# Audio tower on one core: logits two pieces later, splits between reciprocals, first rows from contiguous copies, unread matmuls in four of TensorE's waits

## Chip, cores, metric

The kernel runs on one core of a Trainium2 chip. The metric is the device time of one execution in microseconds (us), the median of several runs.

## What is computed

Cut to what matters here (batch 64, input rows of 10240 samples):

```python
h = relu(cnorm(conv(x, conv0_w, stride 5)))      # 1 -> 128 channels, T = 2048
h = relu(cnorm(conv(h, conv1_w, stride 4)))      # T = 512
h = relu(cnorm(conv(h, conv2_w, stride 2)))      # T = 256
h = relu(cnorm(conv(h, conv3_w, stride 2)))      # T = 128
f = h.transpose(0, 2, 1)                         # features of 64 clips
z = gelu(f @ mlp_w1 + mlp_b1)                    # 128 -> 512
z = gelu(z @ mlp_w2 + mlp_b2)                    # 512 -> 512
imp = sigmoid(z @ mlp_w3 + mlp_b3) + 1e-5        # one logit per clip and time
imp = imp / sum(imp) * 64; cs = cumsum(imp)
pooled = weights_from(cs) @ f                    # 128 -> 64 times
h = relu(cnorm(pooled))
h = h + attention(layernorm(h)); h = h + experts(layernorm(h))
```

cnorm is a normalisation over the channels with the sample variance: a reciprocal, a square root and a product for each position.

## The kernel before

All engines run one program each, written out by hand; what waits for what is set by counting semaphores. TensorE is PE, VectorE DVE, ScalarE ACT, GpSimd POOL, SyncE SP.

**Start.** The 64 clips are taken in four sets of 16. For a set, x lies in `xs` (128 partitions, 256 positions of stride 5 each). The variance of conv0's output is worked out from x itself in eight steps: PE transposes (L1004), ACT moves the result to `XT0` (`turned_out`, L621), PE multiplies (L1016), DVE reduces (`quadratic`, L783, L786, L789). Then `inverse` adds epsilon and takes the reciprocal (L807, L809), `roots` the square root (L631). Eleven rows follow, one for each of ten taps and one for the bias: `scale(m)` multiplies a phase of `xs`, which is read with a step of five numbers, by `rstd0`, read with a step of four (L801; L803 for the last row), ACT rounds the product (`high`, L627), DVE takes the remainder (`low`, L819), and SP stores both parts to HBM as soon as `low` is done (`store`, L483, 256 KB). When all rows have landed SP loads the first two clips back (L506), and conv0 (L1037) of the first clip starts. PE has no work between its last variance step and that load.

**Groups.** A step g works on four clips: conv1 of group g (L1055), conv2 of g-1 and conv3 of g-2 (L1080), with conv0 of the next clips between. The variances of a group go through `variances` (PE, L1105), `inverse_variances` (DVE: L956, then four reciprocals of 128 columns, L960), `batch_roots` (ACT, L684, which needs another activation table than gelu does, and so one table load before it and one behind), a store and broadcasting loads by SP (L488, L497), and then `normalise` (DVE, L862), `relu` (ACT, L675) and `split` (L881, L883).

**MLP.** Four clips are a group i (16 groups, `importance_mlp`). A group has eight pieces, numbered j = 0 to 7, in the order

```python
MLP_ORDER = ((2, 0), (1, 0), (1, 1), (2, 1), (1, 2), (1, 3), (2, 2), (2, 3))
```

A piece (2, k) is a block of the second layer of group i, 12 matmuls (L1472) on `A`, and a piece (1, k) a block of the first layer of group i+1, 3 matmuls on the split features (`Fp` or `wc`). Each piece ends with a gelu on ACT (L1375), and PE may begin a piece only when the gelu of the third piece before it is done (three banks). DVE follows in the order of the pieces: `split_z` for a first-layer piece (L1418, L1420), `weigh` for a second-layer piece (L1427, L1430: times `w3`, summed over k), and at the end of a group `split_f(i + 2)` (L1408, L1410), on which PE's piece (1, 0) of group i+1 waits. `logits(e)` (PE, L1485) sums four groups' weighed rows over the channels, after piece j = 2 of groups 4, 8 and 12. These four rows of `weigh` are then free, and DVE's first `weigh` of that group waits for this.

The MLP begins while the last convolutions run: `pull(ahead_steps, n)` takes n further pieces of it at places written by hand. LAST (18) is the last step g; in it only the variances of the last conv3 tile are left, beside MLP pieces of groups 2 and 3. PE's counterpart is in `convolutions.tensor`.

**Tail.** `pool_attend_experts` works in rounds k of two groups: the front part (pooling), attention ("first", "second") and the experts, each a round apart. Round 0 comes right behind the MLP, round 8 (ROUNDS) has only the experts of groups 14 and 15: `turn_normed` (L1860), `hidden0` (L1914), two `hidden` layers (L1924), `outputs` (L1932), each with ACT's work between.

## Time and profile before

| | us |
|---|---|
| median of 3 runs | 1086.29 |
| lowest and highest | 1086.01, 1090.44 |
| profiled execution, its own time | 1088.19 |
| its span | 1086.4 |
| TensorE busy in it | 1014.5 (93%) |
| VectorE busy | 776.9 (72%) |
| ScalarE busy | 608.8 (56%) |
| GpSimd busy | 330.5 (30%) |
| mean granted TensorE clock | 0.978 |

The terms of a sum come from the span; the profiled execution's own time lies 1.8 us above its span and 1.9 us above the median. Rows name an engine, a line, the tile written and the tiles read; the figures in square brackets are the time for which the engine stood idle just before, and what ended it. PEclk is the granted clock of TensorE as a share of 2.4 GHz: 0.50 is 1.2 GHz.

### The profile page before, as it was taken

To read this page: it belongs to the slowest core of one execution; us is meant where nothing else is said; L and a number is where in the kernel's file an instruction comes from. 1 tells how busy PE (TensorE), PEld (TensorE's weight loads), DVE (VectorE), ACT (ScalarE), POOL (GpSimd) and SP (SyncE) were. 2 spreads that over 40 slices of the span, in tenths; PEclk is the share of its full clock that TensorE was granted. 3 is DMA by queue.
4 is the path that set the end of the run, shared out by engine and by line. 5 is a ranking of instruction groups with operands and counts; after the bars stand their busy time and mean duration, and the time that the engine had idled before them with its cause. 6 is when DMAs were issued, how large, how long until landed. Compare 5 with 4: busy or idle time off the path is not lost.

```text
span 1086.4 us, 15985 instructions
## 1 busy us (share of the span) xinstructions
PE 1014.5 (93%) x5004; PEld 793.4 (73%) x5004; DVE 776.9 (72%) x1717; ACT 608.8 (56%) x1147; POOL 330.5 (30%) x753
## 2 busy tenths in 40 slices
PE   6499999999999999999999998889999999799998
PEld 5378777777767877776777785666877677578887
DVE  6857777687786777777666778765556676799982
ACT  2345667566576566666656666643344333476765
POOL 1112344223343222333322230104002413387831
PEclk9699999999999999999999999999999999899998
DMA  2612245313425322435332321120000000122322
GB/s 68 171 31 70 74 124 152 80 41 99 111 87 151 98 51 70 128 111 144 95 84 53 87 79 50 50 94 18 1 1 1 1 2 1 55 60 70 85 74 55
DMA packets 62417, 77.98 MB, mean 72 GB/s; under 512 B 16201, under 2 KB 44716, under 8 KB 59836
## 3 DMA queue, kind: packets, MB, share of 16 engines
q1 hardware_dynamic: 57084, 60.10, 19.3%
q0 software_dynamic: 4960, 16.77, 6.2%
q8 instruction: 40, 0.66, 0.3%
q14 instruction: 45, 0.37, 0.1%
q10 hardware_dynamic: 288, 0.08, 0.0%
HBM read 54.51 MB, written 13.93 MB: 63 GB/s over the span
## 4 chain that ended last, share of the span: by engine, by line
PE 57%; DVE 20%; issue 7%; DMA 7%; ACT 6%; POOL 2%; SPq 1%; DVEq 0%; ACTq 0%; POOLq 0%
PE bank L1055 22%; PE bank L1472 15%; PE bank L1080 5%; DMA RB<-roots 5%; PE bank L1037 3%; DVE N L862 3%; DVE A L881 2%; PE bank L1105 2%; PE bank L1924 2%; DVE A L852 2%; DVE iv L960 2%; DVE ps L801 1%; PE bank L1016 1%; DVE st L1708 1%; DVE A L883 1%
## 5 line engine op out<-in xcount | busy, mean ns | idle before, releaser
L1055 PE MATMUL bank<-A,wc 128*128 128x512 f32 x1536 | 406.9, 399 | 1.9 <-DVE A L852 1.9
L1055 PEld LDWEIGHTS bank<-A,wc 128*128 128x128 f32 x1536 | 286.1, 189 | 79.1 <-issue 15.1
L852 DVE SCALAR_TENSOR_TENSOR A<-bank,A 128x512 fp32r<-128x512 f32 x256 | 170.9, 683 | 117.1 <-ACT A L643 115.2
L643 ACT ACTIVATE A<-bank 128x512 fp32r<-128x512 f32 x256 | 148.7, 598 | 92.5 <-PE bank L1037 89.5
L1472 PE MATMUL bank<-A,R 128*128 128x512 f32 x768 | 184.9, 395 | 5.8 <-ACT Y L1375 4.1
L1472 PEld LDWEIGHTS bank<-A,R 128*128 128x128 f32 x768 | 144.3, 189 | 44.3 <-ACT Y L1375 6.2
L1080 PE MATMUL bank<-A,wc 128*128 128x512 f32 x576 | 153.8, 402 | 14.9 <-DVE A L883 14.9
L1080 PEld LDWEIGHTS bank<-A,wc 128*128 128x128 f32 x576 | 106.0, 188 | 49.2 <-DVE A L883 25.7
L1037 PE MATMUL bank<-R,W 128*128 128x512 f32 x256 | 101.1, 399 | 20.8 <-DMA R<-scratch 20.8
L654 ACT ACTIVATE Y<-bank,bc 128x512 f32<-128x512 f32 x112 | 76.9, 686 | 71.9 <-PE bank L1055 49.5
L1375 ACT ACTIVATE Y<-bank,cols 128x512 f32<-128x512 f32 x64 | 43.9, 688 | 121.0 <-PE bank L1472 121.0
L558 POOL DMA_DIRECT2D R<-scratch x62 | 33.1, 533 | 254.9 <-PE bank L1037 243.9
L675 ACT ACTIVATE AF<-N,cols 128x512 f32<-128x512 f32 x96 | 79.5, 853 | 35.4 <-DVE N L862 35.1
L580 POOL CAST A<-A 128x2 fp32r<-128x2 f32 (+1 forms) x96 | 34.7, 362 | 177.2 <-DVE A L883 175.1
L862 DVE TENSOR_TENSOR N<-RB,Y 128x512 f32<-128x512 f32 x112 | 74.9, 685 | 16.7 <-DMA RB<-roots 16.3
L656 ACT ACTIVATE sq<-bank,bc 128x512 f32<-128x512 f32 x112 | 76.6, 684 | 0.0
L1430 DVE SCALAR_TENSOR_TENSOR raw<-Y,cols,raw 128x512 f32<-128x512 f32 x48 | 38.3, 799 | 50.9 <-ACT Y L1375 50.7
L1601 POOL TENSOR_TENSOR sd<-sd,power 128x4 f32<-128x4 f32 (+1 forms) x48 | 46.0, 958 | 89.3 <-DVE sd L1715 89.3
L1037 PEld LDWEIGHTS bank<-R,W 128*128 128x128 f32 x256 | 48.8, 191 | 32.0 <-issue 20.9
L883 DVE TENSOR_TENSOR A<-AF,A 128x512 fp32r<-128x512 f32 x96 | 66.8, 696 | 3.3
L960 DVE RECIPROCAL iv<-vs 128x128 f32<-128x128 f32 x72 | 64.8, 928 | 0.6
L569 POOL CAST A<-A 128x2 fp32r<-128x2 f32 x256 | 47.1, 234 | 45.5 <-issue 38.1
(162 smaller groups left out, 1323.0 us busy)
## 6 DMA issues: line engine op xcount, KB each, us to landing
RB<-roots SPq DMA_DIRECT2D x112, 256.0 KB, 4.1
scratch<-S SPq DMA_DIRECT2D x44, 256.0 KB, 2.5
R<-scratch POOLq DMA_DIRECT2D x62, 176.0 KB, 3.4
GW<-wx SPq DMA_DIRECT2D x64, 129.0 KB, 2.2
R<-scratch POOLq DMA_DIRECT2D x62, 88.0 KB, 3.7
xs<-in_xpad SPq DMA_DIRECT2D x4, 642.5 KB, 6.6
wx<-in_wr SPq DMA_DIRECT2D x1, 2064.0 KB
out<-O SPq DMA_DIRECT2D x16, 128.0 KB, 2.0
```

The lines of the kernel that those rows point to most:

```text
L643: nc.scalar.activation(A0[:, slot, 0, r, 1:T1 + 1], P0[r][:, :], ACT.Relu).then_inc(h0_high, 1)
L654: nc.scalar.activation(sums_of(par, tile), src[:, :], ACT.Identity, bias=bias)
L656: nc.scalar.activation(squares_of(par, tile), src[:, :], ACT.Square, bias=bias).then_inc(y_done, 1)
L675: nc.scalar.activation(dst, src, ACT.Relu, scale=cols[:, CG + level - 1:CG + level], bias=cols[:, CN + level - 1:CN + level]).then_inc(rel ...
L852: nc.vector.scalar_tensor_tensor(A0[:, slot, 1, r, 1:T1 + 1], P0[r][:, :], 0.0, A0[:, slot, 0, r, 1:T1 + 1].bitcast(F32), ALU.max, ALU.sub ...
L862: nc.vector.tensor_tensor(N[:, slot, :], RB[:, at % NWIDE, :], sums_of(1 - par, tile), ALU.mult)\
L883: nc.vector.tensor_tensor(lo, src, hi.bitcast(F32), ALU.subtract).then_inc(al_done, 1)
L960: nc.vector.reciprocal(iv[:, c], vs[:, c]).then_inc(iv_done, 1)
L1037: nc.tensor.matmul(P0[r][:, :], W0[:, :], R[:, slot, :].rearrange("p (e r q) -> p r e q", e=CHUNKS, r=4)[:, r], start=True, stop=True)\
L1055: mm = nc.tensor.matmul(conv_bank(g, s)[:, :], wc1[:, w, tap, :], A0[:, s % 2, x, r, o:o + T1], start=(n == 0), stop=(n == 23))
L1080: mm = nc.tensor.matmul(dst[:, :], wc23[:, wp, first + tap, :], buf[:, x, psi, cl, o:o + w], start=(n == 0), stop=(n == 11))
L1472: mm = nc.tensor.matmul(bank[z_bank(n)][:, :], lhs, rhs, start=(kc == 0 and at == 0), stop=(kc == depth - 1 and at == 2))
```

## The change

1. First rows: ACT copies each of the ten phases of `xs` to a contiguous tile `xd` between its `turned_out` steps; the reciprocal and the root of the first set are done in two halves, the root written to `rd` in the order of the rows; `scale_apart` multiplies contiguous tiles. Sets 1 to 3 stay as they were.
2. Unread matmuls at the start: 128x512, of zeros (`W1` set to zero at the start), into bank 7, which nobody reads: two behind each of the rows 5 to 10, and 17 behind the last row.
3. LAST: DVE takes one MLP piece between every two of the four reciprocals, and none behind them; ACT takes a fourth gelu ahead of `batch_roots` and one fewer behind it.
4. MLP: `split_f(i + 2)` right behind the split of piece (1, 3); `logits` two pieces later on PE and one on ACT; in groups 4, 8 and 12 the first two `weigh` moved behind `split_f`.
5. Tail: three unread matmuls of 128x256 in round 0 ahead of `turn_probs`, three ahead of `attend`, and two at the start of round 8.

```diff
         def roots(group):
-            act.wait_ge(inv_ready, group + 1)
+            act.wait_ge(inv_ready, group)
...
+        def taken_apart(k):
+            nc.scalar.activation(xd[:, k].rearrange("p (r q) -> p r q", r=4), phases(k), ACT.Copy).then_inc(s.apart, 1)
+
+        def root_half(h):
+            act.wait_ge(s.inv_half, h + 1)
+            q = slice(h * CH // 8, (h + 1) * CH // 8)
+            ins = nc.scalar.activation(rd[:, :].rearrange("p (r q) -> p r q", r=4)[:, :, q],
+                                       var0[:, :].rearrange("p (q r) -> p r q", r=4)[:, :, q], ACT.Sqrt)
+            if h:
+                ins.then_inc(rstd_ready, 1)
+
+        act.wait_ge(x_in, 16)
         for j in range(NSTEP):
             turned_out(j)
-        roots(0)
+            if j:
+                taken_apart(j - 1)
+        for k in range(NSTEP - 1, K0):
+            taken_apart(k)
+        for h in range(2):
+            root_half(h)
...
-                pull(ahead_steps, 3)
+                pull(ahead_steps, 3 if g < LAST else 4)
                 batch_roots(g)
...
-                order = [gelu_ahead] * 3 + relus
+                order = [gelu_ahead] * 2 + relus
...
+        nc.vector.memset(W1[:, 0, :].bitcast(F32), 0.0).then_inc(s.idle_set, 1)
...
-        pull(inverse(0), 2)
+        def inverse_half(h):
+            cols_of = slice(h * CH // 2, (h + 1) * CH // 2)
+            nc.vector.reciprocal(var0[:, cols_of], rstd0[:, cols_of]).then_inc(s.inv_half, 1)
+
+        def scale_apart(m):
...
+                nc.vector.tensor_tensor(ps[:, m % 3, :], xd[:, m], rd[:, :], ALU.mult).then_inc(scaled, 1)
+            else:
+                nc.vector.tensor_copy(ps[:, m % 3, :], rd[:, :]).then_inc(scaled, 1)
...
+            if g == LAST:
+                for _ in range(4):
+                    pull(ahead_steps, 1)
+                    pull(between, 1)
             pull(between, 5)
...
-                pull(ahead_steps, 6 if g < LAST else 3)
+                pull(ahead_steps, 6 if g < LAST else 0)
...
+        def unread(n):
+            for _ in range(n):
+                nc.tensor.matmul(bank[7][:, :], W1[:, 0, 0:P], W1[:, 0, :], start=True, stop=True)
+
+        pe.wait_ge(s.idle_set, 1)
+        for m in range(UNREAD_FROM, NTAP):
+            pe.wait_ge(high_ready, m + 1)
+            unread(UNREAD_ROW)
+        pe.wait_ge(low_ready, NTAP)
+        unread(UNREAD_LOAD)
...
+UNREAD_FROM, UNREAD_ROW, UNREAD_LOAD = 5, 2, 17
...
-                if j == 4 and i and i % SUMS == 0:
+                if j == 5 and i and i % SUMS == 0:
                     logits(i // SUMS - 1)
...
+                elif (i and i % SUMS == 0) and k < 2:
+                    pass
                 else:
+                    if (i and i % SUMS == 0) and k == 2:
+                        weigh(i, 0)
+                        weigh(i, 1)
                     weigh(i, k)
...
-                if j + 1 == len(mlp_order(i)) and i + 2 < NG:
+                if (layer, k) == (1, KC - 1) and i + 2 < NG:
                     split_f(i + 2)
...
-                        if j == 2 and i and i % SUMS == 0:
+                        if j == 4 and i and i % SUMS == 0:
                             logits(i // SUMS - 1)
...
+                nc.tensor.matmul(bank[7 if k == 0 else 4][:, 0:2 * P], ident[:, :], F[:, 0:2 * P], start=True, stop=True)
...
+            if k == ROUNDS:
+                unread(2)
             for q in groups(k, "experts"):
                 turn_normed(1, expert_bank, q)
...
+            if k == 0:
+                unread(3)
             for q in groups(k, "second"):
                 turn_probs(q)
...
+            if k == 0:
+                unread(3)
             for q in groups(k, "second"):
                 attend(q)
```

The first place is DVE's order in LAST (`vs` and `iv` are the variances and their reciprocals, `raw` the weighed rows, `A<-sq` the splits of the first layer's output, `N` the last normalisation). Before:

```order
L956 TENSOR_SCALAR vs<-bank 128x512
L960 RECIPROCAL iv<-vs 128x128 x4
L1427 TENSOR_SCALAR raw<-Y,cols 128x512
L1418 CAST A<-sq 128x512
L1420 TENSOR_TENSOR A<-sq,A 128x512
L1418 CAST A<-sq 128x512
L1420 TENSOR_TENSOR A<-sq,A 128x512
L862 TENSOR_TENSOR N<-RB,Y 128x512
L1430 SCALAR_TENSOR_TENSOR raw<-Y,cols,raw 128x512
```

and now:

```order
L1484 TENSOR_SCALAR raw<-Y,cols 128x512
L1001 TENSOR_SCALAR vs<-bank 128x512
L1005 RECIPROCAL iv<-vs 128x128
L1475 CAST A<-sq 128x512
L1477 TENSOR_TENSOR A<-sq,A 128x512
L1005 RECIPROCAL iv<-vs 128x128
L1475 CAST A<-sq 128x512
L1477 TENSOR_TENSOR A<-sq,A 128x512
L1005 RECIPROCAL iv<-vs 128x128
L1487 SCALAR_TENSOR_TENSOR raw<-Y,cols,raw 128x512
L1005 RECIPROCAL iv<-vs 128x128
L903 TENSOR_TENSOR N<-RB,Y 128x512
```

Two splits and a `weigh` now stand between the first and the last reciprocal; the two splits of the next pieces stand behind `N`, as before.

The second place is DVE's order at the end of MLP group 3 (`wc` is the split of the features of group 5). Before:

```order
L1418 CAST A<-sq 128x512
L1420 TENSOR_TENSOR A<-sq,A 128x512
L1430 SCALAR_TENSOR_TENSOR raw<-Y,cols,raw 128x512 x2
L1408 CAST wc<-F 128x512
L1410 TENSOR_TENSOR wc<-F,wc 128x512
```

and now:

```order
L1475 CAST A<-sq 128x512
L1477 TENSOR_TENSOR A<-sq,A 128x512
L1465 CAST wc<-F 128x512
L1467 TENSOR_TENSOR wc<-F,wc 128x512
L1487 SCALAR_TENSOR_TENSOR raw<-Y,cols,raw 128x512 x2
```

The feature split has moved ahead of two `weigh`, and these wait for the gelus of the group's last two pieces.

## Rows read from the trace of the kernel before

**Rows 1.** The chain that ended last, 20 to 60 us: start, us, what.

```profile
26.46 0.33 DVE S L819
26.79 0.59 DVE ps L801
...
35.42 2.47 DMA scratch<-S
...
38.42 3.70 DMA R<-scratch
```

**Rows 2.** Who waited for whom, TensorE, 0 to 60 us: in total, times, longest.

```profile
PE bank L1037 <- DMA R<-scratch: 20.8, 1, 20.8
```

**Rows 3.** Windows: start:end, us, busy by engine (count), granted clock, DMA share, GB/s.

```profile
26.80:35.40 8.60, 0.00 (x0) 0.00 (x0) 8.45 (x20) 3.86 (x10) 0.00 (x0) 0.50 0.76 255
44.00:46.00 2.00, 1.71 (x4) 1.16 (x4) 2.00 (x4) 1.36 (x4) 1.12 (x2) 0.50 0.56 129
```

**Rows 4.** Timeline, 690 to 727 us: start, us, engine, line, work [idle before].

```profile
692.78 1.67 PE L1472 MATMUL bank<-Fp,W 128*128 128x512 f32 x6 [1.37 <-DVE Fp L1410]
713.99 3.39 DVE L960 RECIPROCAL iv<-vs 128x128 f32<-128x128 f32 x4
718.06 1.28 ACT L1375 ACT_TABLE_LOAD   x1
720.10 5.73 PE L1472 MATMUL bank<-A,R 128*128 128x512 f32 x24 [2.56 <-ACT Y L1375]
723.29 0.69 DVE L862 TENSOR_TENSOR N<-RB,Y 128x512 f32<-128x512 f32 x1 [3.48 <-DMA RB<-roots]
726.83 3.03 PE L1472 MATMUL bank<-A,R 128*128 128x512 f32 x12 [1.00 <-DVE A L1420]
```

**Rows 5.** Timeline, the feature split of group 5 and what follows it.

```profile
736.99 1.10 DVE L1420 TENSOR_TENSOR A<-sq,A 128x512 fp32r<-128x512 f32 x1
742.39 1.43 DVE L1408 CAST wc<-F 128x512 fp32r<-128x512 f32 x1
745.47 2.67 PE L1472 MATMUL bank<-wc,W 128*128 128x512 f32 x6 [1.81 <-DVE wc L1410]
```

**Rows 6.** Timeline, the same TensorE pieces of group 8.

```profile
803.76 1.66 PE L1472 MATMUL bank<-wc,W 128*128 128x512 f32 x6
```

**Rows 7.** Timeline, the end of group 10.

```profile
845.16 2.58 DVE L1430 SCALAR_TENSOR_TENSOR raw<-Y,cols,raw 128x512 f32<-128x512 f32 x2
850.11 1.69 PE L1472 MATMUL bank<-Fp,W 128*128 128x512 f32 x6 [1.78 <-DVE Fp L1410]
```

**Rows 8.** Windows in three waits and behind them, columns as in rows 3.

```profile
717.50:720.10 2.60, 0.04 (x2) 0.01 (x1) 2.24 (x5) 2.57 (x4) 0.00 (x0) 1.00 0.02 6
...
746.00:749.00 3.00, 3.00 (x14) 1.23 (x12) 0.00 (x0) 1.38 (x2) 2.76 (x3) 0.50 0.00 0
852.00:855.00 3.00, 3.00 (x8) 2.30 (x7) 2.93 (x4) 0.52 (x1) 2.32 (x4) 0.50 0.00 0
1071.00:1080.00 9.00, 8.60 (x34) 7.34 (x34) 0.00 (x0) 4.11 (x12) 0.00 (x0) 0.50 0.06 13
```

**Rows 9.** Timeline of TensorE, the experts of rounds 7 and 8.

```profile
1058.18 1.73 PE L1914 MATMUL bank<-XT,wi 64*128 64x256 f32 x8 [0.25 <-ACT XT L1633]
...
1061.10 2.05 PE L1924 MATMUL bank<-HF,GW 128*128 128x128 f32 x16
...
1070.07 1.11 PE L1860 MATMUL bank<-ident,Xa 128*128 128x128 f32 x4 [0.88 <-DVE Xa L1776]
1071.23 2.92 PE L1914 MATMUL bank<-XT,wi 64*128 64x256 f32 x8
1074.51 6.59 PE L1924 MATMUL bank<-HF,GW 128*128 128x128 f32 x32 [0.35 <-ACT HF L1660]
```

**Rows 10.** Waits of TensorE in 928 to 966 us, columns as in rows 2.

```profile
PE bank L1896 <- ACT PR L1648: 2.7, 4, 1.7
```

**Rows 11.** A window over rounds 0 and 1, columns as in rows 3.

```profile
940.00:966.00 26.00, 23.40 (x160) 18.97 (x159) 23.80 (x116) 16.28 (x47) 17.69 (x22) 0.87 0.23 68
```

More of the change, by code:

```diff
@@ L150 @@
         ("prod", [P, 2, STEP_T * K0], F32), ("red", [P, 2, STEP_T], F32), ("var0", [P, CH], F32), ("rstd0", [P, CH], F32))
+FRONT = (("xd", [P, K0, CH], F32), ("rd", [P, CH], F32))
 SET_ROWS = (("S", [P, SR, 2, CH], F32R), ("ps", [P, 3, CH], F32))
@@ L190, in buffers @@
     with ExitStack() as at:
-        skip(at, "gap3", FIRST_FREE * GS * T3 * 4)
+        lay(at, FRONT)
+        skip(at, "gap3", FIRST_FREE * GS * T3 * 4 - row_bytes(FRONT))
         lay(at, SETS)
@@ L297, in __init__ @@
         self.one_set = sem("one_set")
+        self.idle_set = sem("idle_set")
         self.tail_loaded = sem("tail_in")
@@ L308, in __init__ @@
         self.ones_set = sem("ones_set")
+        self.apart = sem("apart")
+        self.inv_half = sem("inv_half")
         self.ident_in = sem("ident_in")
@@ L407, in convolutions @@
     ps, S, wraw, wmean, w0, w0k, w0m, w0t, w0p = sb["ps"], sb["S"], sb["wraw"], sb["wmean"], sb["w0"], sb["w0k"], sb["w0m"], sb["w0t"], sb["w0p"]
-    part0, S0 = sb["part0"], sb["S0"]
+    part0, S0, xd, rd = sb["part0"], sb["S0"], sb["xd"], sb["rd"]
     x_in, c0_in, w_in, const_in, ones_set = s.x_in, s.c0_in, s.w_in, s.const_in, s.ones_set
@@ L819, in low @@
             nc.vector.tensor_tensor(at[:, 1, :], ps[:, m % 3, :], at[:, 0, :].bitcast(F32), ALU.subtract).then_inc(low_ready, 1)
-        pull(inverse(0), 2)
+        def inverse_half(h):
+            cols_of = slice(h * CH // 2, (h + 1) * CH // 2)
+            nc.vector.reciprocal(var0[:, cols_of], rstd0[:, cols_of]).then_inc(s.inv_half, 1)
+        def scale_apart(m):
+            if m == 0:
+                dve.wait_ge(rstd_ready, 1)
+            if m >= 3:
+                dve.wait_ge(low_ready, m - 2)
+            if m < K0:
+                dve.wait_ge(s.apart, m + 1)
+                nc.vector.tensor_tensor(ps[:, m % 3, :], xd[:, m], rd[:, :], ALU.mult).then_inc(scaled, 1)
+            else:
+                nc.vector.tensor_copy(ps[:, m % 3, :], rd[:, :]).then_inc(scaled, 1)
+        dve.wait_ge(var_ready, NSTEP)
+        chain(nc.vector.tensor_scalar(rstd0[:, :], var0[:, :], 1.0 / (P - 1), EPS, ALU.mult, ALU.add))
+        for h in range(2):
+            inverse_half(h)
         for m in range(NTAP + 1):
             if m < NTAP:
-                scale(m)
+                scale_apart(m)
             if m:
@@ L1934, in outputs, with unread @@
             mm.then_inc(out_done, 1)
+        def unread(n):
+            for _ in range(n):
+                nc.tensor.matmul(bank[7 if k == 0 else 4][:, 0:2 * P], ident[:, :], F[:, 0:2 * P], start=True, stop=True)
         pe.wait_ge(tail_loaded, 16 * TAIL_LOADS)
```

## The prediction

> **What bounds the kernel now.** The table gives TensorE 93% of the span, so I looked for the places where it is not fed, not for the busiest lines. I read the chain of waits first. For 20 to 42 us it runs through VectorE's eleven first rows, the last store and the load of the first clips [rows 1]; TensorE stands idle for 20.8 us until that load lands [rows 2], and when it starts its clock is at the lower level, 1.2 GHz, which the window of 44 to 46 us still shows [rows 3]. From 46 to 640 us TensorE is nearly full and the change touches nothing. Then I read the timeline of 690 to 930 us for the idle times printed with TensorE's instructions: 1.37, 2.56 and 1.00 us around LAST [rows 4], 1.81 us before piece (1, 0) of group 4 [rows 5], 1.78 us before that of group 11 [rows 7]. Last the windows: behind the 1.81 and the 1.78 us the clock is 0.50, behind 2.56 us it is 1.00, and from 1071 to 1080 us it is 0.50 with TensorE almost always busy [rows 8].
>
> **First rows.** A row costs VectorE 0.59 us for the strided product and 0.33 us for the remainder [rows 1]. The contiguous product has the shape and the operands of the remainder, so I price it at 0.33: 0.26 us less. Eight rows in the steady pattern and the first two products give 10 x 0.26 = 2.6 us, and the halved reciprocal, half of whose root now lies beside it, 0.2 us: 2.8 us if VectorE sets the pace. The stores may set it. In 26.8 to 35.4 us the DMA engines are 76% busy at 255 GB/s [rows 3], so 262 kB take 262 / (255 / 0.76) = 0.78 us at full share, more than the new 0.66 us a row. With ten store times behind the first, 7.8 us instead of 9.2, only 1.4 us are gained there and 0.3 at the first row: 1.7 us. I take 2.0, near the stores' end. SP issues one store a row and no more than before; ScalarE's ten copies stand between its steps and in its wait for the reciprocal, where it has nothing else. The price of reading with a step of five numbers on ScalarE no row shows; if it were twice a plain copy's the last copies would cost 0.1 to 0.5 us, which is in the range.
>
> At this place a table is loaded for the root, now behind the copies. The one load that my rows show took 1.28 us and the gelu followed at once [rows 4], so it ends before half of the reciprocal is done. The Trainium skill (ScalarE: Activation LUTs, "What ACT_TABLE_LOAD costs") counts a drain besides, about 2.66 us in all for a switch. By that page of the Trainium skill the root would start some 0.6 us later and this term would be 1.4 instead of 2.0.
>
> **Unread matmuls at the start.** 29 of them fill TensorE's wait from row 5 on. At full clock 24 such matmuls take 5.73 us, the last one's end included [rows 4], 0.23 each in the stream, so about 0.45 each at 1.2 GHz, so even if the first 12 and three more run slow, 15 x 0.45 + 14 x 0.23 = 10 us, from about 29.5 to 39.5 us. The load lands 20.8 us behind the last variance step today, at 42.1, and with the rows 2.0 earlier at 40.1. They end in time, by little. If the clock is then up, conv0's first four matmuls and conv1's first few, busy from 42.2 to 46 us at half speed, gain 1.0 us on the path (ScalarE and VectorE between them keep their times). Bounds 0 and 1.3. I take 1.0.
>
> **LAST.** This is the part I expect to lose. Today the last reciprocal ends at 713.99 + 3.39 = 717.38 and `N` starts 5.91 us later, when the roots have gone through HBM [rows 4]. Behind the start of `N`, one `weigh` and two splits bring TensorE to 726.83, 3.54 us in all; without `N`'s 0.69 that `weigh` with two splits is 2.85 us. The change puts just such a set between the reciprocals, so the last one, the root, its store, its loads and `N` come 2.85 us later, at 726.1; behind it stand `N` and two splits, some 2.8 us. TensorE's piece (2, 0) of group 3 then starts at 728.9 instead of 726.83: 2.1 us lost, although the 2.56 us wait before (2, 2) goes. It does not go for good: ScalarE does the gelus of (1, 2) and (1, 3) behind the late root and the second table load, so (2, 3) waits instead, and between its end and 728.9 TensorE stands idle for some 3 us. A wait of 1.81 us cost the clock [rows 5, 8], one of 2.56 did not; after 3 us I expect it to fall. The price is what it was there: 3.0 us at half speed in the window, 1.5 us of work lost, with the edges 1.6. LAST: 3.7 us lost, bounds 0 and 5.5.
>
> **MLP.** `split_f` in front of two `weigh`. For group 5 it could start when the split at 736.99 ends, 738.1, and even at today's slowed pace, 3.1 us from 742.39 to TensorE's start, it would end at 741.2, while TensorE asks for it at 743.66 [rows 5]. The wait of 1.81 goes, and with it the fall of the clock: six matmuls took 2.67 us against 1.66 in group 8 [rows 5, 6], and the clock was at 0.50 to 749 [rows 8], 1.6 us in all: 3.4. For group 12 the two `weigh` in front cost 2.58 us [rows 7], so the split comes 2.58 earlier and the 1.78 wait goes, with the same fall of the clock behind it, 1.6: 3.4. The 1.37 us at 692.78 [rows 4] goes too, but that split now stands in front of the normalisations on which conv2 waits; I take 0.5, bounds 0 and 1.4. Logits later: the same matmuls, and VectorE's first `weigh` no longer stands in front of the splits; TensorE had no wait from it, so nothing. What waits for the weighed rows is the gelu of the same piece two groups on, far behind. MLP: 7.3 us gained, bounds 4.5 and 8.
>
> **Tail.** Round 8: two matmuls of 128x256, 0.43 us each by the four that took 1.73 [rows 9], lie in the wait of 0.88 us before 1070.07 [rows 9] and cost at most 0.1. If they hold the clock, the transposes (1.11) gain 0.3, `hidden0` 2.92 - 1.73 = 1.2, and the two layers, 6.59 us where sixteen records take 2.05 at full clock, could gain 2.5, of which ScalarE's work between them leaves 1.5: 3.0 us, bounds 0 and 3.6. Round 0: three matmuls of 1.3 us lie in a wait of 1.7 [rows 10], three more ahead of `attend`, where TensorE waits as well, for nothing. What they save is nothing either: VectorE is busy for 23.80 of the 26 us that follow [rows 11] and TensorE waits for it.
>
> **Sum.** -2.0 - 1.0 + 3.7 - 7.3 - 3.0 = -9.6 us. The profiled execution took 1088.2, so 1078.6; it stood 1.9 above the median of its runs, and the same change on the median gives 1076.7.
>
> **Rivals.**
> - *The last experts stay slow.* The two matmuls do not hold the clock. For: it falls there behind a wait of only 0.88 us [rows 9], and this round has others of its own to come. Against: they fill just that wait. Tail 0 instead of 3.0: 1079.7. Chance 0.22.
> - *LAST costs little.* The clock holds over its 3 us as over 2.56, or SP's transfers come sooner than in my sum: 0.5 to 2 us lost, and the time is 1074. For: rows 8, first line. Against: rows 8, second line. Chance 0.2.
> - *The 3.4 us of group 12 don't come*, because GpSimd slows VectorE there and the next split is late in its place: 1080.1. Against: behind the split stand two `weigh` whose results TensorE does not need there. Chance 0.1.
> - *Slower: the clock stays down behind LAST.* From 1070 on TensorE was busy and the clock stayed at 0.50 for 10 us [rows 8]. Each such microsecond costs 0.5. The rest of the change brings 13.3 us, LAST's wait takes 2.1, so from 22 us of half clock behind 728.9 on the kernel is slower than before; at 30 us it is 1090. Nothing in the MLP's dense stream speaks for so long a fall; both falls there were over within 4 us. Chance 0.03.
> - *The change does not do what it says*, the clock at the start not rising and the stores holding the rows back: 1.7 in place of 3.0, 1078. Inside the range, chance 0.1.
>
> **How the numbers follow.** The forecast has 0.35. The range from the forecast takes in 1074 and both upper cases and the bounds of LAST: 1072.5 to 1081.5. 0.5% of this kernel, about what its measurement can tell from no change, is 5.4 us: faster means under 1080.9. All cases but the slow one and a sum of two misses lie under it: faster 0.83, the same 0.14, slower 0.03.
>
> **What would show it.** Products of about 0.41 us against 0.67 in the first rows, conv0's first matmul near 40 us, the clock at 1.00 there. `N` of LAST starting some 2.8 us further behind its variances, and idle times of TensorE near 2.5 and 3 us in LAST. No wait for `wc` in group 4 or `Fp` in group 11, and the clock at 1.00 behind them. The clock at 1.00 in 1060 to 1070. The prediction is wrong if the waits at the feature splits remain, if LAST does not lengthen, or if the clock falls in the last round as before.

## The result, and the profile after

| | kernel before | changed kernel |
|---|---|---|
| median of 10 runs, us | 1087.55 | 1082.36 |
| lowest and highest | 1084.58, 1092.52 | 1078.84, 1086.65 |
| profiled execution, its own time | 1088.19 | 1086.65 |
| its span | 1086.4 | 1084.8 |
| mean granted clock in it | 0.978 | 0.986 |

The medians lie 5.2 us apart. Taken over all runs, the changed kernel needs 0.9945 of the time before, 95% interval 0.9926 to 0.9963: 6.0 us less (4.0 to 8.0), faster by just over 0.5%. All gains below are such ratios times the median of the kernel before. Predicted were 9.6 us less and a range up to 1081.5; the median lies 0.9 us above it. The kernel before stood 1.3 us higher in these runs than in the three that the prediction went by, which is part of it, but the gain itself came out 3.6 us short. The trace shown here is that of the highest of the ten executions, so a second one of the same kernel is read beside it further down.

The windows of the changed kernel (columns as in rows 3) show the clock at the places that the prediction named:

```profile
42.90:44.00 1.10, 1.06 (x4) 0.67 (x4) 0.00 (x0) 0.50 (x2) 0.00 (x0) 1.00 0.97 205
...
46.00:50.00 4.00, 4.00 (x11) 3.13 (x10) 1.92 (x4) 1.20 (x2) 0.56 (x4) 0.50 0.34 74
...
717.50:720.10 2.60, 2.60 (x13) 2.17 (x12) 2.57 (x5) 1.78 (x2) 0.00 (x0) 1.00 0.00 0
...
731.00:736.00 5.00, 4.79 (x11) 3.80 (x12) 2.61 (x5) 0.03 (x1) 0.00 (x0) 0.50 0.81 274
746.00:749.00 3.00, 2.13 (x10) 1.46 (x9) 2.97 (x3) 0.69 (x1) 3.00 (x3) 1.00 0.00 0
852.00:855.00 3.00, 3.00 (x14) 2.44 (x14) 2.90 (x3) 2.06 (x3) 2.83 (x4) 1.00 0.00 0
900.00:904.00 4.00, 4.00 (x14) 3.11 (x13) 2.38 (x5) 0.00 (x0) 3.75 (x5) 0.60 0.03 6
1071.00:1080.00 9.00, 7.53 (x49) 5.72 (x48) 1.10 (x4) 5.59 (x18) 0.63 (x1) 1.00 0.15 31
```

A fall is a drop of the granted clock from 1.00 to 0.50. The falls behind 745 and 851 us and that of the last round [rows 8] are gone. Three others stand in their place: from 44 to 51 us, from 730 to 737 and at 900.

**The start.** Timeline of the changed kernel, all engines:

```profile
27.92 8.43 SPq L488 DMA_DIRECT2D scratch<-S  x11
28.14 0.42 DVE L842 TENSOR_TENSOR S<-ps,S 128x256 fp32r<-128x256 f32 x1
28.48 0.42 DVE L855 TENSOR_TENSOR ps<-xd,rd 128x256 f32<-128x256 f32 x1
...
35.09 0.42 ACT L632 ACTIVATE S<-ps 128x256 fp32r<-128x256 f32 x1 [1.48 <-DMA scratch<-S]
...
35.55 4.63 PE L1076 MATMUL bank<-W 128*128 128x512 f32 x19 [0.75 <-ACT S L632]
...
42.94 1.17 PE L1093 MATMUL bank<-R,W 128*128 128x512 f32 x4 [2.76 <-DMA R<-scratch]
44.98 0.77 PE L1111 MATMUL bank<-A,wc 128*128 128x512 f32 x1 [0.87 <-DVE A L893]
...
45.97 2.33 PE L1111 MATMUL bank<-A,wc 128*128 128x512 f32 x5
```

The product takes 0.42 us, as forecast. But VectorE's pace is not what counts: ScalarE stands before the last row for 1.48 us, until the store of an earlier row has left its buffer. The unread matmuls end at 40.18, 2.76 us ahead of the load. conv0's first four then take 1.17 us where they took 2.05, and behind them the clock falls: five matmuls of conv1 take 2.33 us, where at full clock, at 56.94 us, they take 1.32.

**LAST.** Timeline of the changed kernel; its rows answer to rows 4:

```profile
715.36 0.69 DVE L1001 TENSOR_SCALAR vs<-bank 128x512 f32<-128x512 f32 x1
...
719.46 2.88 PE L1534 MATMUL bank<-A,R 128*128 128x512 f32 x12
...
721.26 0.95 DVE L1005 RECIPROCAL iv<-vs 128x128 f32<-128x128 f32 x1
...
724.92 3.01 PE L1534 MATMUL bank<-A,R 128*128 128x512 f32 x12 [2.58 <-ACT sq L1432]
728.34 0.69 DVE L903 TENSOR_TENSOR N<-RB,Y 128x512 f32<-128x512 f32 x1 [6.13 <-DMA RB<-roots]
731.21 5.49 PE L1534 MATMUL bank<-A,R 128*128 128x512 f32 x12 [3.28 <-DVE A L1477]
736.50 1.77 PE L1534 MATMUL bank<-Fp,W 128*128 128x512 f32 x6
...
748.80 2.99 PE L1534 MATMUL bank<-A,R 128*128 128x512 f32 x12 [0.86 <-DVE A L1477]
751.75 1.65 PE L1534 MATMUL bank<-wc,W 128*128 128x512 f32 x6
```

Piece (2, 2), at 719.46, is no longer waited for; the wait of 2.58 us stands before (2, 3) instead, as the prediction had it. `N` starts 13.0 us behind the variances (L1001), where the kernel before had 10.0 (713.26 to 723.29). TensorE waits for 2.58 and 3.28 us where it waited for 2.56 and 1.00: 2.3 us more. Behind the longer wait twelve matmuls take 5.49 us instead of 3.03. The wait of 1.81 us before (1, 0) of group 4 [rows 5] has gone, but the split before it is now 0.86 us late, and while GpSimd works, from 742 to 754 us, VectorE's casts of 0.42 us take 1.42.

**Behind that.** The wait of 1.78 us at 850 [rows 7] is gone. One of 1.24 us before the transposes of Xa, which the kernel before had at 898.67, is now 2.32, and the clock falls behind it. The last round runs at full clock. Timeline of the changed kernel:

```profile
899.34 0.77 PE L1922 MATMUL bank<-ident,Xa 128*128 128x128 f32 x4 [2.32 <-DVE Xa L1838]
...
1070.40 1.08 PE L2000 MATMUL bank<-F,ident 128*128 128x256 f32 x4
1071.82 0.77 PE L1922 MATMUL bank<-ident,Xa 128*128 128x128 f32 x4 [0.33 <-DVE Xa L1838]
1072.73 1.79 PE L1976 MATMUL bank<-XT,wi 64*128 64x256 f32 x8
1074.97 2.05 PE L1986 MATMUL bank<-HF,GW 128*128 128x128 f32 x16 [0.46 <-ACT HF L1722]
1077.36 2.19 PE L1986 MATMUL bank<-HF,GW 128*128 128x128 f32 x16 [0.34 <-ACT HF L1729]
```

### The profile page after: what moved, and what is told of

Read it like the earlier page. It is cut to its first block, busy times and chain, and to the rows that moved or that the text cites. A ratio compares the mean times of both kernels' runs of the same rounds, so it can differ in the third digit from the quotient of the medians.

```text
span 1084.8 us, 16098 instructions
## 1 busy us (share of the span) xinstructions
PE 1022.0 (94%) x5049; PEld 801.4 (74%) x5049; DVE 778.8 (72%) x1719; ACT 614.9 (57%) x1158; POOL 330.2 (30%) x753
## 4 chain that ended last, share of the span: by engine, by line
PE 58%; DVE 20%; issue 7%; DMA 6%; ACT 5%; POOL 2%; SPq 1%; DVEq 0%; ACTq 0%; POOLq 0%
PE bank L1111 22%; PE bank L1534 15%; PE bank L1136 5%; DMA RB<-roots 4%; DVE N L903 3%; PE bank L1093 3%; DVE A L922 2%; PE bank L1161 2%; PE bank L1986 2%; DVE A L893 2%; DVE iv L1005 2%; PE bank L1061 1%; DMA scratch<-S 1%; DVE st L1770 1%; DVE A L924 1%
## 5 line engine op out<-in xcount | busy, mean ns | idle before, releaser
L1534 PE MATMUL bank<-A,R 128*128 128x512 f32 x768 | 187.4, 399 | 9.4 <-DVE A L1477 4.6
```

The costliest lines, as they stand in the source:

```text
L1534: mm = nc.tensor.matmul(bank[z_bank(n)][:, :], lhs, rhs, start=(kc == 0 and at == 0), stop=(kc == depth - 1 and at == 2))
```

## The experiments

Sixteen experiments ran, beside runs of the kernel before on the same chips. To compare traces whose starts differ by about 1.5 us, I cut each at six marks: VectorE's first reciprocal of set 0, SP's issue of the first load of clips, SP's first store of roots, the gelu's first table load near 650 us, the table load of the importance step near 824 and that of the tail's exponential near 931. In the expectations "group 13" is the step LAST.

| kernel | ratio to before (interval) | reciprocal to loads | reciprocal to first roots | importance from 650 | to exponential | to the end |
|---|---|---|---|---|---|---|
| before | | 15.11 | 65.56 | 173.13 | 107.54 | 154.90 |
| before, second trace | | 15.12 | 65.80 | 173.89 | 107.61 | 154.94 |
| before, third trace | | 15.11 | 65.82 | 174.37 | 105.93 | 152.64 |
| changed | 0.9945 (0.9926 to 0.9963) | 14.81 | 66.62 | 174.51 | 105.09 | 151.79 |
| changed, second trace | 0.9935 (0.9911 to 0.9958) | 14.82 | 65.49 | 170.52 | 105.08 | 151.98 |
| 1 LAST undone | 0.9928 (0.9912 to 0.9943) | 14.82 | 65.73 | 168.41 | 103.40 | 151.89 |
| 2 28 unread | 0.9920 (0.9901 to 0.9939) | 14.78 | 65.76 | 170.69 | 105.11 | 152.01 |
| 3 none at the start | 0.9928 (0.9903 to 0.9953) | 13.90 | 64.78 | 170.41 | 105.06 | 151.86 |
| 4 = 1 and 2 | 0.9910 (0.9890 to 0.9931) | 14.76 | 65.79 | 168.82 | 105.03 | 151.90 |
| 5 only LAST | 1.0007 (0.9986 to 1.0027) | 15.10 | 68.00 | 174.90 | 105.97 | 151.64 |
| 6 no tail | 0.9953 (0.9931 to 0.9974) | 14.85 | 67.75 | 170.60 | 105.03 | 154.84 |
| 7 = 1 and 3 | 0.9917 (0.9886 to 0.9947) | 13.88 | 66.67 | 168.31 | 103.47 | 151.93 |
| 8 = 1, plain f32 | 0.9892 (0.9865 to 0.9920) | 14.80 | 64.39 | 168.63 | 105.07 | 152.73 |
| 9 fetch early | 0.9890 (0.9864 to 0.9915) | 13.89 | 63.57 | 172.04 | 103.40 | 152.17 |
| 10 = 9, split late | 0.9878 (0.9855 to 0.9901) | 13.89 | 63.21 | 168.59 | 103.23 | 152.13 |
| 11 only MLP | 0.9926 (0.9900 to 0.9952) | 15.10 | 65.56 | 169.19 | 103.49 | 151.55 |
| 12 = 7, nine buffers | 0.9904 (0.9878 to 0.9931) | 13.88 | 64.82 | 169.17 | 103.48 | 151.99 |
| 14 only tail | 0.9972 (0.9953 to 0.9990) | 15.11 | 65.49 | 173.54 | 106.06 | 151.71 |

The first stretch repeats to 0.1 us wherever the edits ahead of it are the same. The others differ between executions of one kernel by up to 4 us, mostly with the number and place of the clock's falls.

**1. LAST undone.** The lines of the change in LAST back as they were:

```diff
-                pull(ahead_steps, 3 if g < LAST else 4)
+                pull(ahead_steps, 3)
-                order = [gelu_ahead] * 2 + relus
+                order = [gelu_ahead] * 3 + relus
-            if g == LAST:
-                for _ in range(4):
-                    pull(ahead_steps, 1)
-                    pull(between, 1)
-                pull(ahead_steps, 6 if g < LAST else 0)
+                pull(ahead_steps, 6 if g < LAST else 3)
```

> The changed kernel with the work around group 13 (LAST) in its old order; all else as changed. Theory A (LAST's new order costs about 4.8 us: 2.3 of a later start of TensorE's piece behind the normalisations, 2.5 of half clock behind the wait of 3.28 us, of which the new wait of 0.86 us before piece (1, 0) of group 4 is a consequence): about 10.5 us faster than the kernel before, 4.5 faster than the changed one; no wait over 2.6 us and the clock at 1.00 from 700 to 760 us. Rival B (LAST costs 0.5 to 2 us and the missing gain is lost elsewhere): 6.5 to 8 us faster than before. Rival C (the fall of the clock at 732 us only took the place of that at 746 us, which comes back without it): the clock at 0.50 somewhere in 745 to 750 us, 8 us faster than before.

Measured: 7.8 us under the kernel before, interval 6.2 to 9.6. That shuts out theory A's 10.5 and is rival B's 6.5 to 8. The stretch of 168.41 is 2.1 us less than in the changed kernel's second trace, not 4.5. The clock held at 745 to 750, so rival C falls, but against theory A it fell in 719 to 724, behind the wait of 2.57 us over which the kernel before had kept it. What all traces show of LAST's new order is a longer second wait: 1.56 to 3.28 us in six, against none to 1.89 in the twelve with the old order.

**2. 28 unread matmuls.**

```diff
-UNREAD_FROM, UNREAD_ROW, UNREAD_LOAD = 5, 2, 17
+UNREAD_FROM, UNREAD_ROW, UNREAD_LOAD = 5, 2, 28
```

> The changed kernel with 28 unread matmuls in place of 17 behind the last remainder, so that they end within 0.5 us of the load's landing instead of 2.76 us before it. Theory A (the clock fell at 44.0 us because TensorE stood idle for 2.76 us ahead of the first clips, and half clock until 50.9 us costs 1.7 us more than the cold start did before): clock 1.00 from 42 us on, 2.7 us faster than the changed kernel, 8.7 faster than the kernel before. Rival B (the clock falls again whatever stands ahead of the load, because the first clips wait for ScalarE and VectorE, 0.87 us behind conv0's first four): the clock at 0.50 from about 44 us on again and the time within 0.5 us of the changed kernel's, 6 us under the kernel before. Rival C (matmuls overrun the load's landing): first conv0 up to 1 us later relative to the last store.

Measured: the wait ahead of conv0 0.59 us, the clock 1.00 behind it; 8.7 us under the kernel before. Yet the stretch to the first roots is 65.76, as with a cold start: the clock fell at 77 us, behind conv1's waits, instead. This trace puts the fall at 44 down to the idle 2.76 us; kernel 4 below doesn't. And the gain is only safe if no other wait takes it.

**3. No unread matmuls at the start.**

```diff
-        for m in range(UNREAD_FROM, NTAP):
-            pe.wait_ge(high_ready, m + 1)
-            unread(UNREAD_ROW)
-        pe.wait_ge(low_ready, NTAP)
-        unread(UNREAD_LOAD)
```

> The changed kernel without its unread matmuls at the start; the first rows from copies stay. Theory A: the clock is at 0.50 until about 46 us as in the kernel before, not until 50.9 us, so this is 1.5 us faster than the changed kernel, 7.5 us faster than before. Rival B (the unread matmuls gain the 1.0 us predicted for them): 1 us slower than the changed kernel, 5 us faster than before. For the rows alone: conv0's first matmul 19.2 us behind the last variance step, not 18 (predicted), in this and the two other runs.

Measured: 7.8 us under the kernel before, beside theory A's 7.5; rival B's 5 lies just outside the interval of 5.1 to 10.6. And a surprise: the loads are issued 13.90 us behind the reciprocal, not 14.8. Without the unread matmuls the stores end 0.9 us sooner. The queue view of the changed kernel for 31 to 34 us (queue, packets, MB, share of 16 engines; then issues, KB each, median us to landing), and under it that of kernel 9 for the same 3 us, show what differs:

```profile
q1 hardware_dynamic: 1032, 0.99, 99.4%
q8 instruction: 1, 0.02, 2.0%
...
scratch<-S SPq DMA_DIRECT2D x5, 256.0 KB, 4.3
```

```profile
q1 hardware_dynamic: 1072, 1.03, 99.9%
...
scratch<-S SPq DMA_DIRECT2D x5, 256.0 KB, 3.1
```

One transfer of instructions (0.02 MB by the view, 16384 bytes in the trace) lies among the stores of the changed kernel, and stores land in 4.3 us instead of 3.1. In the kernel before and in kernel 3 it comes after 44 us, when TensorE has begun with the clips. The Trainium skill (Runtime: NRT & Kernel Launch, "Instruction fetch mechanics") says that an engine's sequencer fetches its next block of instructions with a DMA queue of its own and that this cost is mostly hidden. The trace agrees with the queue; here the cost is 0.9 us of the path.

**4. Both.** 

> Both edits of the first two kernels: LAST in its old order and 28 unread matmuls behind the last remainder. Theory A: 10.5 + 2.7 = 13 us faster than the kernel before, the version that beats both. If LAST costs 0.5 to 2 us: 9 to 11 us faster. If neither edit brings anything: 6 us.

Measured: 9.8 us under the kernel before, interval 7.5 to 12.0, so not theory A's 13. The clock fell at 45, 724 and 895 us. The first of these came although the unread matmuls ended 0.71 us ahead of conv0:

```profile
42.61 1.15 PE L1089 MATMUL bank<-R,W 128*128 128x512 f32 x4 [0.71 <-DMA R<-scratch]
...
45.28 2.33 PE L1107 MATMUL bank<-A,wc 128*128 128x512 f32 x5
```

So a short wait ahead of the load makes this fall rarer, but doesn't rule it out. With 17 unread matmuls and 2.8 to 3.3 us of wait it came by 44 us in all four traces; in kernels 2, 4, 8, 9 and 10, with at most 1.1 us of wait, in one of five.

**5. Only LAST**, the diff of kernel 1 applied the other way to the kernel before. 

> The kernel before with the new order of group 13 (LAST) alone. Theory A (this order costs 1.9 us in its own right: the splits between the reciprocals put the roots, their way through HBM and TensorE's piece behind the normalisations later, with a wait of about 3.3 us there): 1.5 to 2.5 us slower than the kernel before when the clock falls as often as there, up to 4 with a fall behind the wait; from the table load ahead of group 13's roots to the one of the importance step 2 us longer than the kernel before. Rival B (the cost seen in the changed kernel comes from its other edits, the feature splits ahead of the normalisations): within 0.5 us of the kernel before.

Measured: 0.8 us slower, interval from 1.5 faster to 2.9 slower, which takes in both. The trace has theory A's wait without the other edits: TensorE waits for 2.58 and 3.06 us, and 1.76 for the feature split. The stretch is 174.90 against 173.13 to 174.37. But behind that 1.76 the clock held, as it did in the last round.

**6. No unread matmuls in the tail.**

```diff
-            if k == ROUNDS:
-                unread(2)
...
-            if k == 0:
-                unread(3)
```

> The changed kernel without the unread matmuls of the tail. Theory A (the two of round 8 hold the clock through the last experts): the stretch from the first exponential's table load to the end 154.9 us as before, not 151.8; clock at 0.50 for some 10 us from about 1065 on; 3 us slower than the changed kernel, 3 to 5 us under the kernel before. Rival B (the clock held by chance, since waits of 2.6 us now hold it and now don't): the stretch at 151.8 to 153 us, within 1 us of the changed kernel.

Measured: the stretch 154.84 and the clock 0.50 over 1066 to 1076 us, as theory A has it. The time, 5.1 us under the kernel before (2.8 to 7.5), lies 0.9 to 2.0 us above that of the changed kernel, whose ratios are 0.9945 and 0.9935, so it decides for neither.

**7. LAST undone, none at the start.** 

> The changed kernel with group 13 in its old order and no unread matmuls at the start. Theory A (the start's unread matmuls bring an instruction fetch among the first rows' stores, which lengthens them by 0.9 us, and win no clock that is not lost again; LAST costs 1.9): the last store's landing and the loads' issue 13.9 us behind the first half reciprocal, not 14.8; 1.9 us faster than the run with LAST in its new order and no unread matmuls, so 10 to 11 us under the kernel before. Rival B (LAST's old order brings nothing by itself): 8 us under the kernel before.

Measured: 13.88 us to the loads, 9.0 under the kernel before (5.8 to 12.4, which takes in both), 168.31 against 170.41 with LAST's new order. Here the cold clock rose only at 47.4 us and fell again at 78.

**8. Plain f32 operands for ten unread matmuls.**

```diff
-                nc.tensor.matmul(bank[7][:, :], W1[:, 0, 0:P], W1[:, 0, :], start=True, stop=True)
+                nc.tensor.matmul(bank[7][:, :], W1[:, 0, 0:P].bitcast(F32), W1[:, 0, :].bitcast(F32), start=True, stop=True)
...
-        for m in range(UNREAD_FROM, NTAP):
+        for m in range(UNREAD_FROM, NTAP, 2):
...
-UNREAD_FROM, UNREAD_ROW, UNREAD_LOAD = 5, 2, 17
+UNREAD_FROM, UNREAD_ROW, UNREAD_LOAD = 5, 1, 7
```

> As the run before, but with 10 unread matmuls at the start whose operands are plain f32 (each takes as long as four of the others): one at rows 5, 7 and 9 and seven behind the last remainder, 10 instructions instead of 29 or 40. Theory A (it is the number of instructions that brings TensorE's instruction fetch into the stores): no instruction fetch between 27 and 36 us, the loads issued 13.9 us behind the first half reciprocal, clock 1.00 at conv0's first matmul: the roots' first store 1 us nearer than without unread matmuls if the clock then holds, the same if it falls once on the way; 10 to 12 us under the kernel before. Rival B (the stores are slowed by TensorE's reads of SBUF, not by the fetch): the loads issued 14.8 us behind the first half reciprocal again.

Measured: 14.80 us to the loads. Each shows as two matmuls in the trace, so twenty and not ten, and the fetch lay at 31 to 32 us again, 2.0 us behind the first of them, though the instructions were ten and not 29: against theory A, ten are enough to bring it there. That left open whether the fetch or TensorE's reads slow the stores. The clock held from 42 to 719 us, and the time is 11.8 us under the kernel before.

**9. The fetch ahead of the stores**, with LAST undone and 28 behind the last remainder.

```diff
         pe.wait_ge(s.idle_set, 1)
+        unread(8)
```

> Group 13 in its old order, 28 unread matmuls behind the last remainder, and eight more right behind TensorE's last gram step, some 5 us ahead of the first store. Theory A (what slows the stores is TensorE's instruction fetch, a DMA of 20 kB that comes about 2 us after its first unread matmuls and so at 31 to 33 us among the stores): the fetch comes near 23 to 25 us, and the loads are issued 13.9 us behind the first half reciprocal instead of 14.8; 0.9 us faster than the same kernel without the eight. Rival B (TensorE's reads of SBUF or its waits slow the stores): the fetch moves and the loads are issued 14.8 us behind it as before.

Measured: the timeline of kernel 9,

```profile
21.46 2.10 PE L1072 MATMUL bank<-W 128*128 128x512 f32 x8
29.66 11.02 PE L1072 MATMUL bank<-W 128*128 128x512 f32 x40 [6.10 <-ACT S L632]
41.45 1.16 PE L1090 MATMUL bank<-R,W 128*128 128x512 f32 x4 [0.76 <-DMA R<-scratch]
```

The transfer of instructions comes at 21.7 us, the loads 13.89 us behind the reciprocal, 0.87 sooner than in kernel 4, which lacks only the eight. TensorE reads SBUF all through the stores and they don't suffer, so rival B falls. To the first roots it takes 63.57 us, 2.0 under the kernel before. 12.0 us faster.

**10. The split of group 15 late again.**

```diff
-                if (layer, k) == (1, KC - 1) and i + 2 < NG:
+                if (layer, k) == ((1, KC - 1) if i < 13 else (2, KC - 1)) and i + 2 < NG:
```

> As the run before, with the feature split of group 15 back behind its group's last weighing. Theory A (that split, put ahead, delays the centred heads Xa by its own 1.1 us, so that TensorE waits 2.3 us for them instead of 1.24): the wait at 889 us is 1.2 us again and a wait of up to 0.5 us for the split comes back at the next group: the stretch from the importance step's table load to the tail's 0.5 us shorter, 1.7 more if the clock then doesn't fall there; 0.5 to 2 us faster than the run before. Rival B (Xa waits for something else): 2.3 us again and no gain.

Measured, timeline of kernel 10:

```profile
888.34 0.77 PE L1919 MATMUL bank<-ident,Xa 128*128 128x128 f32 x4 [1.25 <-DVE Xa L1835]
...
892.35 1.66 PE L1531 MATMUL bank<-wc,W 128*128 128x512 f32 x6 [0.47 <-DVE wc L1464]
```

The wait is 1.25 us again, so the split had delayed Xa; the stretch is 0.2 us shorter, not 0.5. This is the best version: 1075.34 us, 0.9878 (0.9855 to 0.9901), 13.3 us under the kernel before. The change to kernel 9 is within what the measurement tells.

**11. Only the MLP edits**, on the kernel before. 

> The kernel before with the earlier feature splits and later logits alone. Prediction's terms: 0.5 + 3.4 us from the end of the convolutions to the importance step's table load and 3.4 from there to the tail's, 7.3 us in all. Theory A: 5 to 6.5 us, because the clock falls elsewhere for the same 3.4 us behind the wait of 2.56 us in group 13 or of 2.3 us for Xa, so that the waits' 1.4 + 1.8 + 1.8 - 1.1 us go but the clock's 1.6 only sometimes. Rival B (all clock falls stay, the splits' waits move to other operands): under 3 us.

Measured: 8.1 us faster, interval 5.2 to 10.9; above theory A's 5 to 6.5, beside the prediction's 7.3, and no less than the whole change brought (6.0 and 7.1). Its trace is that of the lowest of its six executions: 173.13 to 169.19 and 107.54 to 103.49, with one fall between, at 719 us.

**12. Nine buffers for the first rows**, on kernel 7.

```diff
-SR0 = 6
+SR0 = 9
```

> Group 13 in its old order, no unread matmuls at the start, and nine buffers instead of six for the first rows' parts, so that ScalarE waits for no store. Theory A (the DMA rate of the eleven stores bounds the rows, 0.78 us each): ScalarE's waits of 0.2 to 0.4 us at rows 6 to 10 go, VectorE is done 0.8 us earlier, the stores still end and the loads are issued 13.9 us behind the first half reciprocal. Rival B (the reuse of the buffers bounds them): the loads are issued 13.1 us behind it and the kernel is 0.8 us faster than the one with six.

Measured: ScalarE waits for no store any more, and the loads are issued 13.88 us behind the reciprocal, as with six. VectorE's last remainder ends only 0.2 us sooner. The DMA engines are at 0.94 over 27 to 35.6 us. The rate bounds the rows, not the buffers.

**13 and 15. The kernel before, twice more.** 

> The kernel before, unchanged, another execution with its trace. Theory A (whether the clock falls behind a wait of 1 to 2.6 us differs from execution to execution, so the falls that the prediction read from one trace are not a property of the kernel): at least one of the falls at 745, 851 and 1070 us missing, or a new one at 719 us; the last round's stretch from the exponential's table load either 154.9 us or 151.6. Rival B (the falls belong to the kernel before, and the runs that lacked them differ by their edits): falls at the same three places, 154.9 us.

> The kernel before, unchanged, a third trace. As for the second: by theory A the set of falls differs from that of the first trace in at least one place, by rival B it doesn't.

The windows of the third trace of the kernel before:

```profile
719.00:723.00 4.00, 3.99 (x11) 3.16 (x12) 0.54 (x1) 1.11 (x2) 0.00 (x0) 0.57 0.22 66
745.00:750.00 5.00, 4.37 (x15) 1.77 (x16) 0.83 (x2) 1.37 (x2) 2.78 (x3) 0.66 0.00 0
851.00:855.00 4.00, 4.00 (x19) 3.28 (x18) 3.36 (x5) 1.77 (x3) 2.66 (x6) 1.00 0.01 4
1068.00:1075.00 7.00, 6.10 (x28) 4.65 (x28) 0.84 (x3) 3.17 (x9) 0.37 (x1) 0.76 0.18 37
1075.00:1081.00 6.00, 4.53 (x32) 3.87 (x32) 0.85 (x2) 3.42 (x12) 0.00 (x0) 1.00 0.10 22
```

The second trace fell where the first did. The third did not: a new fall at 719, none at 851 behind the same wait of 1.8 us, and in the last round only some 3 us of half clock instead of 10. Theory A holds. Waits differ too: the one for group 4's feature split was 2.5 us in both these traces, not 1.81. The kernel with LAST alone even shows the last round of the kernel before, with its wait of 0.88 us and no unread matmuls, at full clock:

```profile
1073.07 0.78 PE L1864 MATMUL bank<-ident,Xa 128*128 128x128 f32 x4 [0.88 <-DVE Xa L1780]
1073.98 1.79 PE L1918 MATMUL bank<-XT,wi 64*128 64x256 f32 x8
```

against 1.11 and 2.92 us in rows 9.

**14. Only the two matmuls of round 8**, on the kernel before. 

> The kernel before with two unread matmuls in round 8 alone. Theory A: the stretch from the exponential's table load to the end is 151.9 us in this trace, but as the kernel before also has 151.6 in some of its executions, the median gains 1 to 2 us. Rival B (the fall comes in each execution of the kernel before): 3 us faster, as predicted for this part.

Measured: 3.0 us faster, interval 1.1 to 5.1, which takes in both. The traces speak for A: without these matmuls the last stretch took 154.90, 154.94 and 152.64 us in the kernel before, 154.84, 151.64 and 151.55 in kernels 6, 5 and 11, mean 153.4; in twelve with them 151.7 to 152.7, mean 152.0. The size stays between 1.4 and 3.

The unread matmuls of round 0 can be judged here as well. In eleven traces with them the clock is at half for some 3 us at rounds 0 and 1 (7 in two of them), in seven without for 7 to 10. Kernel 14 has 10 us of it and yet needs 151.71 us to the end, no more than the others: that clock is worth nothing, as the prediction said.

**16. The changed kernel once more.** 

> The changed kernel, unchanged, another execution with its trace. Theory A (the 6.8 us of half clock at 730 us, the wait of 0.86 us behind it, and the 6.8 us from 44.0 us belonged to that execution; its waits of 2.76, 3.28 and 2.32 us belong to the kernel): waits of TensorE within 0.3 us of these where the clock ahead of them is the same, 1.7 to 3.5 us less half clock, the stretch from the convolutions' end to the importance step's table load 170.6 instead of 174.5 us, 5 to 8 us faster than the kernel before. Rival B (they belong to the kernel): 174.5 us again.

Measured: 7.1 us faster, the stretch 170.52. Its timeline in LAST:

```profile
722.36 4.62 PE L1534 MATMUL bank<-A,R 128*128 128x512 f32 x12 [2.57 <-ACT sq L1432]
728.65 3.03 PE L1534 MATMUL bank<-A,R 128*128 128x512 f32 x12 [1.67 <-DVE A L1477]
```

The clock fell behind the first of the two waits, the matmuls took 1.6 us longer, and the second wait was 1.6 us shorter: half clock ahead of a wait costs nothing. In the first trace it fell behind the second wait and cost its whole length, and the splits met GpSimd. This 4 us belonged to that execution.

## Why the prediction was wrong where it was

Means over the traces that share an edit, against its terms:

| term | predicted | measured |
|---|---|---|
| start: rows and unread matmuls | -3.0 | +0.4 (66.04 in six traces, 66.40 in four) |
| LAST | +3.7 | +2.2 (169.15 in eight, 171.35 in five) |
| MLP | -7.3 | -6.8 (173.73 in four to 169.15; 106.62 in five to 104.39 in twelve) |
| tail | -3.0 | -1.4 (153.42 to 152.01) |
| sum | -9.6 | -5.6; timed 6.0 and 7.1 |

The traces of one group differ by up to 2.5 us at the start and 4 in the MLP, so a difference of half a microsecond between means shows nothing. The stretch between the first roots and 650 us, where nothing was changed, is left out: it takes 560.6 to 565 us, in no order. The term that failed is the start. The tail may have failed in part, and LAST cost less than forecast, which hid some of it.

**First rows: too much.** "I take 2.0, near the stores' end": the stores' rate is what bounds them (kernel 12), for which the prediction's own sum gave 1.7, and the rows alone brought 15.11 - 13.89 = 1.2 us. In the changed kernel only 0.3 is left, because the step "SP issues one store a row and no more than before" did not look at who else uses the DMA engines: TensorE's own instructions. The halved reciprocal brought nothing; from the last variance's 22.40 and 23.75 to the first product both kernels take 2.8 us, since two roots of 0.43 us and their waits stand where one stood. The copies took 0.72 us each against 0.42 for the contiguous ones, inside my bound of twice. The Trainium skill (SBUF — State Buffer, "Door 1: The DMA port swizzle (why `[64,N]` ≈ `[32,N]`)") has it that each access in a new 16-byte line pays a penalty, and elements five numbers apart are each in a new one; the trace agrees, 0.72 us. The table load ended at 24.76, and the root started 0.53 us behind it for VectorE's reciprocal alone, so the dearer price of the switch, which the prediction had weighed, did not show.

**Unread matmuls at the start: the gain did not come.** The step that failed is "They end in time, by little". Counted from VectorE's first reciprocal, I had the loads landing at 17.2 us and the matmuls ending at 16.6; the loads landed at 18.6 and the matmuls ended at 15.9, since some seven and not fifteen of them ran at half speed. That left 2.76 us idle, and the clock fell by 44 us in all four traces of this edit. The price itself was right: from the loads' issue to the first roots it took 49.3 to 49.7 us where the clock held (kernels 8, 9 and 10) and 50.4 to 50.7 in five of six traces with the old cold start, some 1.0 less. And the fetch took 0.9 us besides, in each of the seven traces where it lay among the stores. With both kept, as in kernels 9 and 10, the start brings some 2.2 us (1.2 and 1.0) of the 3.0 forecast. The bound of 0 on the lower side had no reason: a matmul that nobody reads still brings instructions to fetch, and a fall that it delays may come where it costs more.

**LAST: right in its waits, open in its clock.** I took 2.1 us of wait and the traces show 2.3 (2.58 + 3.28 against 2.56 + 1.00), before the pieces that the prediction named. The 1.6 us for the clock are not LAST's: the old order has a fall at 718 to 733 us too, in six of the eight traces with the early splits and in one of four without. "One of 2.56 did not" was one execution.

**MLP: right in size, short of one wait.** All three waits for the feature splits went. Of the 1.37 us at 692.78 some 0.9 came back ahead of a convolution and of a later piece (1.27 us for 0.74, 1.24 for 0.87), which leaves the 0.5 that was forecast. Of the 3.4 at group 12's split 1.1 came back as the wait for Xa, which the prediction's sentence on what `split_f` now stands ahead of covered for the normalisations and not for the tail's moments. Here too the clock's share differs between executions: 103.4 or 105.1 us.

**Tail: mechanism right, size open.** The two matmuls do what was said: in none of the twelve traces with them is the clock below full between 960 us and TensorE's last outputs. But I priced the fall as if each execution had it: it cost some 3 us in three of six, 1 in one, none in two. By these means the two matmuls bring 1.4 us; kernel 14, timed, had 3.0.

None of the signs named for a wrong prediction came: the waits at the splits went, LAST lengthened, the last round kept its clock. They watched the terms that held, and only "conv0's first matmul near 40 us" watched the start: it came at 42.94, 1.5 us late if one takes off that this trace's first reciprocal comes 1.35 later. The rivals: "LAST costs little" was nearest in size and was outweighed by the start, for which no rival stood on the losing side. The one there, "does not do what it says", still gave it a gain of 1.7.

## What to carry to other kernels

Most waits here came back in each execution of a kernel; whether TensorE's clock fell behind them did not. Take two or three traces before pricing a fall, and price it by how often it comes. Unread matmuls that end before the data, and instructions added ahead of a stretch in which DMA is full, can cost what they should bring. What worked here: let them reach close to the load, and put a few early, so that their fetch is over before the stores begin (kernels 9 and 10).

## What the runs showed of the hardware that I had not expected

- A single instruction transfer of 16384 bytes in a stretch with the DMA engines at 99% delays the end of eleven stores of 256 KB by 0.9 us (14.8 against 13.9, seven traces against five). Its 2.0% of 16 engines over 3 us is 0.96 us of one engine, about that delay. That each store waits for the engine which carries the transfer would explain it and is not shown.
- Behind the same wait of 0.88 us the clock was at half for 10 us, for 3 or not at all; behind 1.8 us at 851 it fell in two of five traces.
- A matmul of 128x512 with plain f32 operands shows as two of the trace's matmuls.
- Half clock ahead of a wait for data cost nothing: twelve matmuls took 1.6 us longer and the wait behind them was 1.6 us shorter.
